# Layer 0's experts: the second half of a block's weights by SyncE's transfer from DRAM, in place of VectorE's copy

## The chip, the cores and the metric

The kernel runs on one core of a Trainium2 chip. The core has five engines with an instruction stream each: TensorE (PE: matmuls and transposes; its weight loads are shown apart as PEld), VectorE (DVE), ScalarE (ACT), GpSimd (POOL) and SyncE (SP), which issues transfers and computes nothing. They meet only at semaphores. An engine runs its stream in order: an instruction that waits holds up all that stand behind it. The metric is the time of one execution on the device, in microseconds.

## The reference

32 sequences of 128 tokens, width 128, go through two layers. Each layer adds a gated cross-attention over 77 context rows (8 heads of 64 in layer 0, 16 heads of 8 in layer 1), and then a gated mixture of experts: a router picks two of eight experts for a token.

```
x = x + tanh(g) * attention(layernorm(x), context)
# experts of layer 0, per token, for its two experts n with weight w_n
h = xn @ Wl1[n] + bl1[n]                 # 128 -> 512
a, b = h[:256], h[256:]
y = (silu(a) * b) @ Wl2[n] + bl2[n]      # 256 -> 128
x = x + tanh(g) * sum_n w_n * y
```

Layer 1's experts are `gelu(x @ w1[n]) @ w2[n]` with 256 hidden columns. All is float32. So a token of layer 0 needs the 128 x 512 matrix `Wl1[n]` of its expert, of which the first 256 columns make the gate and the last 256 the value.

## The kernel before

One list, the plan (made by `order()`), names all tasks of the program. Each engine goes through this list and issues its own part of each task, so the plan sets the order of every stream, SP's too. It has four phases: attention of layer 0, experts of layer 0, attention of layer 1, experts of layer 1; neighbours overlap at their ends.

Routing writes each token's row to a list in DRAM (`x_rows`), sorted by expert, and cuts the list into blocks of 128 rows of one expert: 71 blocks for layer 0 (`BLOCKS[0]`). Tables, worked out by DVE, hold for a block its expert and its first row. `expert_steps` lays the blocks out in steps. In step s PE does `up` of block s - 2, `turn` of block s and `down` of block s - 4:

- `fetch` (SP, L869): a register is loaded from the table, then the block's 128 rows are brought from DRAM into one of eleven buffers (`XR`). Block s + 10 is asked for in step s; it waits until the `up` of block s - 1 has left the buffer. A fetch of the second part of the list also waits for the tables of that part.
- `turn`: PE transposes the block (L1174), ACT copies the result to `xb` (L1379) and then copies the first 256 columns of the expert's weights from `up0`, where all eight experts lie, into one of four buffers of `block_w` (L1386, `WR` = 4). DVE copies the last 256 columns (L1783) behind its own register load (L759).
- `up`: four matmuls (L1185); ACT makes the gate (L1396), DVE the product (`hide`, L1791).
- `down`: two matmuls (L1205), DVE adds the bias (L1807), ACT's queue stores the block to `y_list` (L1405).

Among the steps stand other tasks. SP has the eight `tail` transfers (L839), eight loads of layer 1's weights (L780, two lines of one helper), and the keys of layer 1's first groups: `k1` results are stored (L876) and laid out again by 24 `k_load` transfers (L896), two of them in every second step. At the end come the first queries: `q1` is stored (L879), and three `q_load` (L901) wait for that store. DVE has the tables of the second part, and `places` (L1750 to L1758), which renumbers rows for the gather, in every second step. POOL gathers a token's two results from `y_list` (L1979); the first twelve tiles may be gathered when the first 47 blocks are stored, and DVE adds them to `x_res` (`combine`, L1819). Layer 1's first group then is normalised, transposed and multiplied on PE (L961, L928) between the blocks. The first score of layer 1 (L1007) stands behind the `up` of the last block and waits for the queries.

Of the kernel before, what the change touches and what calls it, by code (L numbers as in the profile page):

```python
# [17 lines left out]
ALU = mybir.AluOpType  # L18
# [12 lines left out]
NSEQ, SEQ, D, NKEY = 32, 128, 128, 77  # L31
# [132 lines left out]
def attention0_steps(tasks):  # L164
    values = value_halves()
    background = [("ctx", i) for i in range(2, CTX_SETS)] + [("weights1",), ("tables", 0)]
    background += [("expert", 0, e) for e in range(NEXP)] + [("tables", 1)]
    for u in range(NSEQ + 4):
        step = []
        more = prepare_attention0_at(u) if u < NSEQ else ([], [], [], [])  # L170
        if u < NSEQ:
            step += [("score0", u)] + more[0] + [("exp0", u)]
        if 0 <= u - 2 < NSEQ:
            step.append(("weigh0", u - 2))
        if u < NSEQ:
            step += [("v0_load", u)] + values[u][:1] + [("divide0", u)] + more[1]
        if 0 <= u - 1 < NSEQ:
            step.append(("turn0", u - 1))
        if u < NSEQ:
            step += values[u][1:] + [("bias0", u)] + more[2]  # L180
        step += more[3] + tasks.get(u, [])
        if background:
            step.append(background.pop(0))
        if u == NSEQ - 1:
            step += [("fetch", i) for i in range(AHEAD)]
        yield step


# [113 lines left out]
def expert_steps(layer, tasks, begun, after):  # L302

    first, n_blocks = FIRST_BLOCK[layer], BLOCKS[layer]
    dense = dense_tasks(range(DENSE_LATE)) if layer == 1 else []
    dense_at = {16 + (n_blocks - 14) * n // len(dense): t for n, t in enumerate(dense)}
    spread_at = {n_blocks - 12 + 2 * n: ("spread", m) for n, m in enumerate(ON_PE if layer == 1 else ())}
    late = [t for u in sorted(tasks) if u >= begun for t in tasks[u]]
    if layer == 0:
        late += [("turns",)] + [("places", g) for g in range(NG)]  # L310
    tails = [t for t in late if t[0] == "tail"]
    late = [t for t in late if t not in tails]
    rest = False
    fetched = AHEAD
    loads, combines = {}, {}
    for b in range(AMONG[layer]):
        begins = FIRST_DONE[layer] + 6 + (8 * b // 5 if layer == 0 else 11 * b // 10)
        loads.setdefault(begins, []).append(("load", layer, b))
        combines.setdefault(begins + 3, []).append(("combine", layer, b))
    begin_after = max(combines) - len(after)  # L320
    if layer == 0:
        begin_after = min(s for s in combines if ("combine", 0, GS - 1) in combines[s]) - after.index([("norm", NG)])
    for s in range(max(max(combines) + 1, n_blocks + 4 + (layer == 0))):
        step = []
        if 0 <= s - 2 < n_blocks:
            step.append(("up", first + s - 2))
        for _ in range(2):
            known = not tails and not any(t[0] in ("rank", "totals", "blocks") for t in late)
            if fetched <= s + AHEAD and fetched < (n_blocks if known else FIRST_BLOCKS[layer]):
                step.append(("fetch", first + fetched))  # L330
                fetched += 1
        if s < n_blocks:
            step.append(("turn", first + s))
        if layer == 0 and 0 <= s - 2 < n_blocks:
            step.append(("hide", s - 2))
        if 0 <= s - 4 < n_blocks:
            step.append(("down", first + s - 4))
        if 0 <= s - 4 - (layer == 0) < n_blocks:
            step.append(("store", first + s - 4 - (layer == 0)))
        if rest:  # L340
            rest = False
            ready = [t for t in late if t[0] == "scatter" and ("rank",) + t[1:3] not in late]
            if ready:
                late.remove(ready[0])
                step.append(ready[0])
        elif s >= 5 and late:
            step.append(late.pop(0))
            if late and late[0] == ("expert_w",):
                step.append(late.pop(0))
            rest = layer == 0 and step[-1][0] != "scatter"  # L350
        for _ in range(2):
            if tails and not any(t[0] in ("rank", "totals") for t in late):
                step.append(tails.pop(0))
        step += loads.get(s, []) + combines.get(s, [])
        if s in dense_at:
            step.append(dense_at[s])
        if s in spread_at:
            step.append(spread_at[s])
        if 0 <= s - begin_after < len(after):
            step += after[s - begin_after]  # L360
        yield step
# [34 lines left out]
def flamingo_two_layers(nc, a, out):  # L396
# [79 lines left out]
    with ExitStack() as stack:  # L476
# [182 lines left out]
        def x_in(i):  # L659
            slot = i % XR  # L660
            return x_norm[:, slot, :] if slot < X_NEAR else x_far[:, slot - X_NEAR, :]
# [81 lines left out]
        def landed(slot, n, ring):  # L743

            return 16 * len(range(slot, max(n, 0), ring))

        def listed(slot, n):

            return landed(slot, min(n, BLOCKS[0]), YR)
# [26 lines left out]
        def _(sync):  # L776
            w = Waits(sync)

            def load(dst, src, name, scattered=False):
                sync.dma_start(dst, src, allow_slow_non_contiguous=scattered).then_inc(sem("in_" + name), 16)  # L780
# [21 lines left out]
                sync.dma_start(x_rows[k][NEXP * REGION:, :], empty_rows[NEXP * P:, :]).then_inc(sem("spare"), 16)  # L802

            values_out = [0, 0]

            def row_register(entry, most):
                return nc.s_assert_within(sync.value_load(entry), 0, most, skip_runtime_bounds_check_because="the table is made of these")

            for t in plan:
# [15 lines left out]
                elif t[0] == "expert":  # L825
                    layer, e = t[1:]
                    if layer == 0:
                        w.wait_ge("split_mm", place["wvo", 1] + 1)
                        w.wait_ge("weights1", 6)
                        load(up0[:, e, :], a["L0_ffn_Wl1"][e], "up0")  # L830
                    else:
                        w.wait_ge("split_mm", place["k0", NG - 1, NH0 - 1] + 1)
                        w.wait_ge("v0_mm", 2 * CTX_BLOCKS)
                        load(up1[:, e, 0, :], a["L1_ffn_w1"][e], "up1")
# [20 lines left out]
                elif t[0] == "fetch":  # L855
# [11 lines left out]
                        w.wait_ge("pv", NSEQ + layer * U1)  # L867
                    r = row_register(row_of[0:1, k, s:s + 1], SLOTS - P)
                    sync.dma_start(x_in(i), x_rows[layer][bass.ds(r, P), :]).then_inc(sem(f"x_in{i % XR}"), 16)  # L869
                elif t[0] == "rest" and t[1] in ("k1", "q1"):  # L870
                    g = t[2]
                    w.wait_ge("split_lo", place[t[1:]] + 1)
# [51 lines left out]
        def _(pe):  # L924
# [135 lines left out]
            for t in plan:  # L1060
# [107 lines left out]
                elif kind == "turn":  # L1168
                    i = t[1]
                    layer = layer_of(i)  # L1170
                    w.wait_ge(f"x_in{i % XR}", landed(i % XR, i + 1, XR))
                    w.wait_ge("prob_t", 2 * (NSEQ + layer * U1))
                    w.wait_ge("xb", i - 1)
                    pe.transpose(banks[:, X_BANK[i % 2], 0:P], x_in(i)[:, 0:D], ident[:, :]).then_inc(sem("x_turned"))  # L1174
                elif kind == "up":
                    i = t[1]
                    layer = layer_of(i)
                    w.wait_ge("block_w_act", min(i + 1, BLOCKS[0]))
                    w.wait_ge("block_w_dve", i + 1)
                    w.wait_ge("exp", 2 * NSEQ)  # L1180
                    w.wait_ge("shifted", NSEQ + layer * U1)
                    w.wait_ge("hidden", hiddens(i - 1))
# [254 lines left out]
        def _(dve):  # L1437
# [14 lines left out]
            for t in plan:  # L1452
# [306 lines left out]
                elif kind == "block_bias":  # L1759
                    k = t[2]  # L1760
                    w.wait_ge("block_bias_mm", k + 1)
                    dve.tensor_copy(block_bias[:, k, :, 0:PART_BLOCKS[0][k]], banks[:, ROUTE_BANK, 0:4 * PART_BLOCKS[0][k]].rearrange("p (q s) -> p q s", q=4)).then_inc(sem("block_bias"))
                elif kind == "turn":
                    i = t[1]

                    _, k, s = of_block(i)
                    layer = layer_of(i)
                    if layer == 1:
                        w.wait_ge(f"y_out{i % YR}", stored(i % YR, i - YR))
                        w.wait_ge(f"x_in{i % XR}", landed(i % XR, i + 1, XR))  # L1770
                        at = i % (2 * YR)
                        dve.scalar_tensor_tensor(result_at[:, at:at + 1], x_in(i)[:, D + 1:D + 2], block_e[:, k, s:s + 1], x_in(i)[:, D:D + 1],
                                                 ALU.not_equal, ALU.add).then_inc(sem("result_at"))
                    at = expert_register(dve, w, i)
                    w.wait_ge(f"in_up{layer}", 16 * NEXP)
                    w.wait_ge("up", i - WR + 1)
                    if layer == 0:
                        w.wait_ge("split_mm", place["k0", NG - 1, NH0 - 1] + 1)
                        w.wait_ge("v0_mm", 2 * CTX_BLOCKS)
                        src = up0[:, :, :].rearrange("p e n -> p (e n)")[:, HID1:]  # L1780
                    else:
                        src = up1[:, :, :, :].rearrange("p e t n -> p (e t n)")
                    dve.tensor_copy(block_w[:, i % WR, 1 - layer, :], src[:, bass.ds(at, HID1)]).then_inc(sem("block_w_dve"))  # L1783
                elif kind == "hide":
                    i = t[1]
                    _, k, n = of_block(i)
# [228 lines left out]
```

## Time and profile before

| | us |
|---|---|
| median of 3 runs | 743.58 |
| lowest, highest | 742.73, 745.8 |
| the profiled execution | 743.01 |
| its span, first to last instruction | 741.3 |
| PE busy (TensorE) | 625.6 (84%) |
| DVE busy (VectorE) | 553.3 (75%) |
| ACT busy, POOL busy | 442.9, 442.3 (60%) |

All below is one profiled execution. Times in it count from the start of the span; 1.7 us of the execution lie outside the span. Layer 0's experts lie at some 240 to 376 us, its attention before, layer 1 behind. Register loads and the issue of transfers are not counted as busy, so SP has no busy share on the page; its stream is seen in the timeline, as SPq, where a row is the issue of a transfer and not its way through memory. "x2" in a timeline joins equal rows, from the start of the first to the end of the last.

### The profile page before, as it was taken

To read this page: it belongs to the slowest core of one execution; us is meant where nothing else is said; L and a number is where in the kernel's file an instruction comes from. 1 tells how busy PE (TensorE), PEld (TensorE's weight loads), DVE (VectorE), ACT (ScalarE), POOL (GpSimd) and SP (SyncE) were. 2 spreads that over 40 slices of the span, in tenths; PEclk is the share of its full clock that TensorE was granted. 3 is DMA by queue.
4 is the path that set the end of the run, shared out by engine and by line. 5 is a ranking of instruction groups with operands and counts; after the bars stand their busy time and mean duration, and the time that the engine had idled before them with its cause. 6 is when DMAs were issued, how large, how long until landed. Compare 5 with 4: busy or idle time off the path is not lost.

```text
span 741.3 us, 16455 instructions
## 1 busy us (share of the span) xinstructions
PE 625.6 (84%) x4501; PEld 566.4 (76%) x4501; DVE 553.3 (75%) x1931; ACT 442.9 (60%) x1275; POOL 442.3 (60%) x658
## 2 busy tenths in 40 slices
PE   6889788888786989789778888889979897789997
PEld 5668677777775979789767777778868787679885
DVE  3368598888876688887788879878897786655784
ACT  2477567867644656557566666756756655434462
POOL 4034347777866643205658778876756668766662
PEclk9999999999986899999899999989999999999999
DMA  9445657444532345345424525525334102423465
GB/s 258 133 122 136 198 163 211 132 130 142 147 98 85 100 129 153 96 106 141 120 81 121 122 72 111 123 57 126 94 71 108 39 17 89 133 86 98 133 185 164
DMA packets 132774, 89.48 MB, mean 121 GB/s; under 512 B 31508, under 2 KB 121780, under 8 KB 132652
## 3 DMA queue, kind: packets, MB, share of 16 engines
q1 hardware_dynamic: 108540, 62.83, 32.4%
q0 software_dynamic: 7904, 17.19, 7.3%
q10 hardware_dynamic: 16240, 8.41, 4.0%
q8 instruction: 38, 0.62, 0.4%
q14 instruction: 52, 0.43, 0.2%
HBM read 50.73 MB, written 39.85 MB: 122 GB/s over the span
## 4 chain that ended last, share of the span: by engine, by line
PE 37%; DVE 26%; ACT 13%; issue 8%; POOL 7%; DMA 3%; SPq 3%; DVEq 2%; ACTq 0%; POOLq 0%
PE banks L1185 7%; PE banks L1048 5%; PE banks L1205 4%; POOL gathered L1979 3%; ACT prob L1317 2%; DVE row_max L1445 2%; PE banks L1226 2%; PE banks L1015 2%; PE banks L928 2%; PE banks L1216 2%; PE banks L1033 2%; PE banks L1107 1%; ACT xm L1310 1%; POOL v_flat L1932 1%; DVE row_max L1492 1%
## 5 line engine op out<-in xcount | busy, mean ns | idle before, releaser
L1970 POOL DMA_INDIRECT x_rows<-xm,row x120 | 120.9, 1007 | 36.2 <-issue 28.9
L1185 PE MATMUL banks<-xb,up 128*128 128x128 f32 x820 | 120.1, 285 | 23.8 <-DVE hidden L1791 11.7
L1185 PEld LDWEIGHTS banks<-xb,up 128*128 128x128 f32 x820 | 106.7, 198 | 35.0 <-issue 13.4
L1979 POOL DMA_INDIRECT gathered<-y_list,row x64 | 62.7, 980 | 55.1 <-DMA y_list<-y_sb 36.9
L1048 PE MATMUL banks<-v_flat,prob_t 128*128 128x108 f32 (+2 forms) x640 | 86.3, 283 | 7.8 <-POOL v_flat L1932 6.4
L1048 PEld LDWEIGHTS banks<-v_flat,prob_t 128*128 128x128 f32 (+1 forms) x640 | 79.3, 197 | 16.1 <-issue 9.5
L1342 ACT ACTIVATE prob_t<-banks 128x512 f32<-128x512 f32 x192 | 73.5, 442 | 28.1 <-PE banks L1015 28.1
L1205 PE MATMUL banks<-down,hidden 128*128 x536 | 83.5, 280 | 1.6 <-DVE y_sb L1809 1.0
L1985 POOL DMA_INDIRECT y_rows<-y_sb,result_at x63 | 60.8, 965 | 30.7 <-issue 12.7
L1932 POOL TENSOR_TENSOR v_flat<-v_raw,row_head 104x64 f32<-104x64 f32 (+1 forms) x128 | 55.9, 465 | 32.5 <-ACT v_raw L1358 32.2
L1205 PEld LDWEIGHTS banks<-down,hidden 128*128 128x128 f32 x536 | 71.8, 195 | 2.2 <-issue 2.2
L1898 POOL TENSOR_TENSOR prob<-prob,inv_sum 128x616 f32<-128x616 f32 x32 | 39.0, 1218 | 55.8 <-DVE inv_sum L1508 55.6
L1396 ACT ACTIVATE gate<-banks,block_bias 128x128 f32<-128x128 f32 x142 | 44.2, 363 | 43.1 <-PE banks L1185 40.1
L1445 DVE TENSOR_REDUCE row_max<-banks 128x8 f32<-128x616 f32 x64 | 50.4, 788 | 11.7 <-PE banks L1007 11.7
L1015 PE MATMUL banks<-ident,prob 128*128 128x128 f32 (+1 forms) x375 | 56.9, 285 | 0.3 <-POOL prob L1898 0.3
L1783 DVE COPY up<-up 128x256 f32 x134 | 42.6, 318 | 16.1 <-issue 9.0
L1791 DVE SCALAR_TENSOR_TENSOR hidden<-banks,block_bias,gate 128x128 f32<-128x128 f32 x142 | 42.9, 344 | 8.5 <-ACT gate L1396 7.4
L1317 ACT ACTIVATE prob<-banks,row_max 128x77 f32<-128x77 f32 x128 | 30.8, 324 | 29.7 <-DVE row_max L1492 29.7
L1033 PE MATMUL banks<-vo_flat,prob_t 128*128 128x128 f32 (+1 forms) x320 | 44.1, 288 | 4.6 <-ACT prob_t L1342 2.4
L1015 PEld LDWEIGHTS banks<-ident,prob 128*128 128x128 f32 (+1 forms) x375 | 46.7, 148 | 1.5 <-POOL prob L1898 0.5
L1358 ACT ACTIVATE v_raw<-banks 128x512 f32<-128x512 f32 x64 | 28.0, 437 | 30.7 <-PE banks L1107 30.7
L1033 PEld LDWEIGHTS banks<-vo_flat,prob_t 128*128 128x128 f32 (+1 forms) x320 | 41.5, 202 | 5.8 <-ACT prob_t L1342 3.5
(251 smaller groups left out, 1664.5 us busy)
## 6 DMA issues: line engine op xcount, KB each, us to landing
vo_flat<-v_rows SPq DMA_DIRECT2D x32, 256.0 KB
x_norm<-x_rows SPq DMA_DIRECT2D x74, 72.0 KB, 1.9
v_rows<-vo SPq DMA_DIRECT2D x38, 128.0 KB
y_list<-y_sb ACTq DMA_DIRECT2D x71, 64.0 KB
x_far<-x_rows SPq DMA_DIRECT2D x60, 72.0 KB, 1.9
q_rows<-up_raw SPq DMA_DIRECT2D x8, 512.0 KB
q_even<-q_rows SPq DMA_DIRECT2D x12, 256.0 KB
q_odd<-q_rows SPq DMA_DIRECT2D x12, 256.0 KB
```

The costliest lines, as they stand in the source:

```text
L1015: done = pe.transpose(banks[0:chunk_rows[c], PT_BANK[k], c % 4 * SEQ:(c % 4 + 1) * SEQ], flat[:, c * P:c * P + chunk_rows[c]], ident[:, :])
L1033: done = pe.matmul(banks[:, O_BANK, 0:D], prob_t[0:rows, b % 2, c, :], vo_flat[0:rows, b % 2, c, :], start=c == 0, stop=c == CHUNKS - 1)
L1048: done = pe.matmul(banks[:, O_BANK, half * width:half * width + cols], prob_t[0:rows, u % 2, c, :], v1_flat[0:rows, first:first + cols], s ...
L1185: done = pe.matmul(banks[:, UP_BANK[i % 2], part * P:(part + 1) * P], block_w[:, i % WR, part // 2, part % 2 * P:(part % 2 + 1) * P], xb[: ...
L1205: done = pe.matmul(banks[:, Y_BANK[i % 2], 0:D], hidden[:, i % HR, half, :], of_expert(flat[:, (2 * layer + half) * D:], i, D), start=half ...
L1317: done = act.activation(prob[:, b % 2, h, :], banks[:, S_BANK[1], h % 4 * NKEY:(h % 4 + 1) * NKEY], ACT.Exp, bias=row_min[:, b % 2, h:h + ...
L1342: act.activation(dst, banks[0:rows, PT_BANK[k], 0:len(chunks) * SEQ], ACT.Copy).then_inc(sem("prob_t"))
L1445: dve.tensor_reduce(m_view, s_view, AX.X, ALU.max).then_inc(sem("row_max"))
L1932: pool.tensor_tensor(v1_rows[0:rows, b % 2, half, chunks[0]:chunks[-1] + 1, :, 0:DK1], v1_raw[0:rows, chunks[0]:chunks[-1] + 1, half, :, : ...
L1970: pool.indirect_dma_start(out=x_rows[layer][:, :], out_offset=bass.IndirectOffsetOnAxis(ap=row[:, n, c:c + 1], axis=0), in_=xm[:, i % 2, j ...
L1979: pool.indirect_dma_start(out=gathered[:, b % GR, n, :], out_offset=None, in_=y_list[0:blocks_of_tile(0, b) * P, :], in_offset=bass.Indire ...
L1985: pool.indirect_dma_start(out=y_rows[:, :], out_offset=bass.IndirectOffsetOnAxis(ap=result_at[:, i % (2 * YR):i % (2 * YR) + 1], axis=0), ...
```

## The change

For layer 0 DVE's copy of the last 256 columns goes, with its register load. In its place stands a task `weights` for SP: a register is loaded from the table `bias_at` (expert times 128, the expert's first row in the weights as a list of rows), and 128 rows of 256 columns, 128 KB, come from the input in DRAM straight into `block_w`. Blocks 0 to 3 are asked for behind the first ten fetches, block s + 3 in step s ahead of that step's fetch. The task waits until the `up` of block j - 4 has left the buffer and until the rows of block j have landed, since both use one semaphore; PE's `up` waits for 16 counts more of it. The stay of all experts in `up0` is loaded with its first 256 columns alone.

```diff
--- before.py
+++ after.py
         if u == NSEQ - 1:
             step += [("fetch", i) for i in range(AHEAD)]
+            step += [("weights", i) for i in range(WR)]
...
         if 0 <= s - 2 < n_blocks:
             step.append(("up", first + s - 2))
+        if layer == 0:
+            step += [("weights", j) for j in (s + WR - 1,) if WR <= j < n_blocks]
...
+        def rows_in(i):
+
+            return landed(i % XR, i + 1, XR) + landed(i % XR, min(i, BLOCKS[0]), XR)
...
+            weight_rows = a["L0_ffn_Wl1"].rearrange("e d n -> (e d) n")
...
-                        load(up0[:, e, :], a["L0_ffn_Wl1"][e], "up0")
+                        load(up0[:, e, 0:HID1], a["L0_ffn_Wl1"][e][:, 0:HID1], "up0")
...
+                elif t[0] == "weights":
+                    i = t[1]
+                    _, k, s = of_block(i)
+                    w.wait_ge("bias_of", 2 * k + 1)
+                    w.wait_ge(f"x_in{i % XR}", rows_in(i))
+                    w.wait_ge("up", i - WR + 1)
+                    w.wait_ge("split_mm", place["k0", NG - 1, NH0 - 1] + 1)
+                    w.wait_ge("v0_mm", 2 * CTX_BLOCKS)
+                    r = row_register(bias_at[0:1, k, s:s + 1], (NEXP - 1) * D)
+                    sync.dma_start(block_w[:, i % WR, 1, :], weight_rows[bass.ds(r, D), HID1:]).then_inc(sem(f"x_in{i % XR}"), 16)
...
                     w.wait_ge("block_w_act", min(i + 1, BLOCKS[0]))
-                    w.wait_ge("block_w_dve", i + 1)
+                    if layer == 0:
+                        w.wait_ge(f"x_in{i % XR}", rows_in(i) + 16)
+                    w.wait_ge("block_w_dve", i + 1 - BLOCKS[0])
...
-                elif kind == "turn":
+                elif kind == "turn" and t[1] >= BLOCKS[0]:
                     i = t[1]
 
                     _, k, s = of_block(i)
-                    layer = layer_of(i)
...
                     at = expert_register(dve, w, i)
-                    w.wait_ge(f"in_up{layer}", 16 * NEXP)
+                    w.wait_ge("in_up1", 16 * NEXP)
                     w.wait_ge("up", i - WR + 1)
-                    if layer == 0:
-                        w.wait_ge("split_mm", place["k0", NG - 1, NH0 - 1] + 1)
-                        w.wait_ge("v0_mm", 2 * CTX_BLOCKS)
-                        src = up0[:, :, :].rearrange("p e n -> p (e n)")[:, HID1:]
-                    else:
-                        src = up1[:, :, :, :].rearrange("p e t n -> p (e t n)")
-                    dve.tensor_copy(block_w[:, i % WR, 1 - layer, :], src[:, bass.ds(at, HID1)]).then_inc(sem("block_w_dve"))
+                    src = up1[:, :, :, :].rearrange("p e t n -> p (e t n)")
+                    dve.tensor_copy(block_w[:, i % WR, 0, :], src[:, bass.ds(at, HID1)]).then_inc(sem("block_w_dve"))
```

The change puts instructions into SP's stream and takes them from DVE's. On SP, among the loads of layer 1's keys, there stood before, from a fetch over a pair of `k_odd` loads to the next fetch (`TENSOR_LOAD` is the register load, `ISA` the work on the register, `x_far` a fetch's buffer):

```order
L869 DMA x_far<-x_rows0 128x144
L896 DMA k_odd<-k_rows1 8x16x77 x2
L807 TENSOR_LOAD row_of [waits up]
L869 ISA
L869 DMA x_far<-x_rows0 128x144
```

At the same place there stands now (`up1` is the tensor in whose second half `block_w` lies):

```order
L877 DMA x_far<-x_rows0 128x144
L914 DMA k_odd<-k_rows1 8x16x77 x2
L815 TENSOR_LOAD bias_at [waits up,x_in1]
L887 ISA
L887 DMA up1<-in_L0_ffn_Wl1_dram 128x256
L815 TENSOR_LOAD row_of
L877 ISA
L877 DMA x_far<-x_rows0 128x144
```

Between the pair of loads and the fetch stands a block's weights; it is so ahead of every fetch from block 10 on. At the end of the stage, on SP, there stood before, from the last fetch to the queries of layer 1:

```order
L807 TENSOR_LOAD row_of [waits up]
L869 ISA
L869 DMA x_norm<-x_rows0 128x144
L879 DMA q_rows0<-up_raw 128x2x512 [waits split_lo]
L901 DMA q_even<-q_rows0 32x4x512 [waits q_staged]
L901 DMA q_even<-q_rows0 32x4x512 x2
```

There stands now, with the weights of blocks 67 to 70:

```order
L815 TENSOR_LOAD bias_at [waits up,x_in1]
L887 ISA
L887 DMA up1<-in_L0_ffn_Wl1_dram 128x256
L897 DMA q_rows0<-up_raw 128x2x512 [waits split_lo]
L815 TENSOR_LOAD bias_at [waits up,x_in2]
L887 ISA
L887 DMA up1<-in_L0_ffn_Wl1_dram 128x256
L919 DMA q_even<-q_rows0 32x4x512 [waits q_staged]
L919 DMA q_even<-q_rows0 32x4x512 x2
L815 TENSOR_LOAD bias_at [waits up,x_in3]
L887 ISA
L887 DMA up1<-in_L0_ffn_Wl1_dram 128x256
```

The weights of block 68 now stand behind the store of the queries' product, which waits for DVE (`split_lo`), and those of blocks 69 and 70 behind the load of the queries, which waits for that store to land. On DVE, in a step with `places`, there stood before, from the last row of `places` to the bias of the block (`hidden` is the product, `y_sb` the block's result):

```order
L1756 TENSOR_REDUCE row_by<-passed 128x8
L1758 TENSOR_TENSOR row<-row_x,row_by 128x2x4
L759 TENSOR_LOAD expert_of
L1783 ISA
L1783 COPY up<-up 128x256
L1791 SCALAR_TENSOR_TENSOR hidden<-banks,block_bias,gate 128x128 x2
L1801 TENSOR_LOAD bias_at
L1807 ISA
L1807 TENSOR_TENSOR y_sb<-banks,down_bias 128x128
```

There stands now:

```order
L1776 TENSOR_REDUCE row_by<-passed 128x8
L1778 TENSOR_TENSOR row<-row_x,row_by 128x2x4
L1804 SCALAR_TENSOR_TENSOR hidden<-banks,block_bias,gate 128x128 x2
L1814 TENSOR_LOAD bias_at
L1820 ISA
L1820 TENSOR_TENSOR y_sb<-banks,down_bias 128x128
```

The register load and the copy of the weights are gone, and the rest stands in the same order.

## Rows read from the trace of the kernel before

**Rows 1.** Windows: us, busy of PE, PEld, DVE, ACT, POOL; clock, DMA share, GB/s.
```profile
240.00:376.30 136.30, 118.79 (x961) 114.74 (x961) 108.61 (x427) 83.29 (x297) 57.42 (x70) 0.95 0.46 123
302.00:356.00 54.00, 44.63 (x378) 43.14 (x378) 44.34 (x170) 31.79 (x116) 11.81 (x13) 1.00 0.46 115
356.00:376.30 20.30, 18.17 (x131) 17.11 (x130) 14.73 (x53) 12.94 (x42) 12.53 (x14) 0.84 0.54 146
```

**Rows 2.** Chain of waits, 220 to 400 us: start, us, what.
```profile
310.94 0.30 DVEq L759
...
314.94 0.31 DVEq L759
...
329.04 0.89 PE banks L1185 x8
...
330.49 0.89 PE banks L1185 x8
```

**Rows 3.** Groups by line, 235 to 376 us: busy, mean ns, idle before.
```profile
L1783 DVE COPY up<-up 128x256 f32 x71 | 22.9, 323 | 13.6 <-issue 8.2 <-PE banks L1185 3.3
```

**Rows 4.** SP's timeline, first fetches: start, us, line, how many.
```profile
227.60 4.49 SPq L869 DMA_DIRECT2D x_norm<-x_rows  x6
237.63 3.70 SPq L869 DMA_DIRECT2D x_far<-x_rows  x5
```

**Rows 5.** SP's timeline, 336 to 355 us, fetches and `k_odd` loads.
```profile
336.09 1.15 SPq L869 DMA_DIRECT2D x_norm<-x_rows  x2
337.29 1.42 SPq L896 DMA_DIRECT2D k_odd<-k_rows  x2
339.70 1.19 SPq L869 DMA_DIRECT2D x_far<-x_rows  x2
...
354.44 1.15 SPq L869 DMA_DIRECT2D x_norm<-x_rows  x2
```

**Rows 6.** SP's waits, 266 to 356 us: total us, times, longest.
```profile
SPq L807 <- PE banks L1185: 8.6, 15, 2.4
SPq L876 <- DVE up_raw L1459: 1.4, 1, 1.4
```

**Rows 7.** SP's timeline, a load of layer 1's weights between fetches.
```profile
281.00 0.33 SPq L869 DMA_DIRECT2D x_far<-x_rows  x1
281.38 0.42 SPq L780 DMA_DIRECT2D up<-in_L_ffn_w_dram  x1
282.28 0.33 SPq L869 DMA_DIRECT2D x_far<-x_rows  x1
```

**Rows 8.** DMA issues, 240 to 376 us (last: us to landing).
```profile
up<-in_L_ffn_w_dram SPq DMA_DIRECT2D x8, 128.0 KB, 2.3
```

**Rows 9.** SP's timeline, fetches 22 and 23.
```profile
264.30 2.11 SPq L869 DMA_DIRECT2D x_norm<-x_rows  x2
```

**Rows 10.** Timeline, PE's first up.
```profile
241.41 2.06 PE L1185 MATMUL banks<-xb,up 128*128 128x128 f32 x8
```

**Rows 11.** Timeline of PE and its weight loads (PEld), idle in brackets.
```profile
269.31 1.13 PE L1185 MATMUL banks<-xb,up 128*128 128x128 f32 x8 [1.69 <-DVE hidden L1791]
...
348.55 0.97 PEld L1185 LDWEIGHTS banks<-xb,up 128*128 128x128 f32 x8
...
354.65 1.27 PE L1185 MATMUL banks<-xb,up 128*128 128x128 f32 x8 [2.74 <-DVE hidden L1791]
...
358.90 1.83 PEld L1185 LDWEIGHTS banks<-xb,up 128*128 128x128 f32 x8
```

**Rows 12.** Timeline around layer 1's first queries and first score.
```profile
361.75 0.74 PE L928 MATMUL banks<-xt_h,w_h 128*128 128x512 f32 x1
...
364.49 0.39 SPq L879 DMA_DIRECT2D q_rows<-up_raw  x1
...
367.42 2.06 SPq L901 DMA_DIRECT2D q_even<-q_rows  x3
...
376.33 0.52 PE L1007 MATMUL banks<-k_even,q_even 96*128 96x308 f32 x2
```

More of the change, by code:

```diff
@@ L1170, in _ @@
                     layer = layer_of(i)
-                    w.wait_ge(f"x_in{i % XR}", landed(i % XR, i + 1, XR))
+                    w.wait_ge(f"x_in{i % XR}", rows_in(i))
                     w.wait_ge("prob_t", 2 * (NSEQ + layer * U1))
@@ L1762, in _ @@
                     dve.tensor_copy(block_bias[:, k, :, 0:PART_BLOCKS[0][k]], banks[:, ROUTE_BANK, 0:4 * PART_BLOCKS[0][k]].rearrange("p (q s) -> p q s", q=4)).then_inc(sem("block_bias"))
-                elif kind == "turn":
+                elif kind == "turn" and t[1] >= BLOCKS[0]:
                     i = t[1]
                     _, k, s = of_block(i)
-                    layer = layer_of(i)
[L1768 to L1773, printed above, removed]
+                    w.wait_ge(f"y_out{i % YR}", stored(i % YR, i - YR))
+                    w.wait_ge(f"x_in{i % XR}", rows_in(i))
+                    at = i % (2 * YR)
+                    dve.scalar_tensor_tensor(result_at[:, at:at + 1], x_in(i)[:, D + 1:D + 2], block_e[:, k, s:s + 1], x_in(i)[:, D:D + 1],
+                                             ALU.not_equal, ALU.add).then_inc(sem("result_at"))
                     at = expert_register(dve, w, i)
-                    w.wait_ge(f"in_up{layer}", 16 * NEXP)
+                    w.wait_ge("in_up1", 16 * NEXP)
                     w.wait_ge("up", i - WR + 1)
-                    if layer == 0:
-                        w.wait_ge("split_mm", place["k0", NG - 1, NH0 - 1] + 1)
-                        w.wait_ge("v0_mm", 2 * CTX_BLOCKS)
-                        src = up0[:, :, :].rearrange("p e n -> p (e n)")[:, HID1:]
-                    else:
-                        src = up1[:, :, :, :].rearrange("p e t n -> p (e t n)")
-                    dve.tensor_copy(block_w[:, i % WR, 1 - layer, :], src[:, bass.ds(at, HID1)]).then_inc(sem("block_w_dve"))
+                    src = up1[:, :, :, :].rearrange("p e t n -> p (e t n)")
+                    dve.tensor_copy(block_w[:, i % WR, 0, :], src[:, bass.ds(at, HID1)]).then_inc(sem("block_w_dve"))
                 elif kind == "hide":
```

## Prediction

> **What bounds the kernel now.** I read the page's busy times first: TensorE (PE) leads over the span, but that is an average over four phases. The windows that cut the span by stage come next. The change lives in layer 0's experts, 240 to 376 us; there PE is busy 118.8 of 136.3 us and VectorE (DVE) 108.6 [rows 1], so neither is full. The chain of waits says who holds up whom: from 306 to 318 us it runs over DVE, its register loads for a block's copy (L759) and the bookkeeping of `places`, which stands in every second step: two blocks every 4.0 us (314.94 - 310.94). From 327 us it runs over PE at 1.45 us a block (330.49 - 329.04) [rows 2]. So DVE bounds a part of the stage, and the copies that the change removes (71 of 0.32 us, and about 8 us of issue gaps before them [rows 3]) lie there. Were that all, the change would gain.
>
> The timeline of SyncE (SP) is the view that decides. SP is never counted as busy, so the page hides it. With nothing to wait for, a fetch (a register loaded from the table, then a transfer) costs SP (4.49 - 0.33)/5 = 0.83 us in one place and (3.70 - 0.33)/4 = 0.84 in another [rows 4]. From 336 to 355 us SP does two fetches and a pair of `k_odd` loads every 3.6 us (339.70 - 336.09; the five pairs to 354.44 take 18.4), while PE needs 2 x 1.45 = 2.9 us for these two blocks [rows 2, 5]. SP falls behind PE by 0.7 us per pair of blocks, and nobody sees it since fetches run ten blocks ahead. From 266 to 356 us SP waits for others only 8.6 + 1.4 = 10.0 us [rows 6].
>
> **What the change removes.** On DVE, one register load and one copy per block: 22.9 us of copies and up to 8.2 of issue gaps [rows 3]. Of this only the stretch where DVE leads is worth anything. The window 302 to 327 us has some 12 blocks at 2.0 us instead of 1.45, so the removal could give at most 12 x 0.55 = 6.6 us there, and perhaps 2 more before 300 us. ScalarE's own copy stays as it was, and so do PE's instructions.
>
> **What it adds.** SP gets 71 transfers of 128 KB, each with its own register load, in one queue with the 71 fetches, eight tails, eight loads of layer 1's weights, 24 `k` loads and the rest. No row shows such a transfer. Its nearest row is the fetch, the same instruction pair and 128 partitions: 0.83 us. From below: a load of layer 1's weights, 128 KB without a register load, lengthens the distance of two fetches from 0.83 to 1.28 us (282.28 - 281.00), so 0.45 [rows 7]. From above: after a `k_odd` pair the next fetch starts 1.0 us later (339.70 - 337.29 - 1.42) where 0.5 is usual, so a register load behind a transfer of another shape can cost 0.5 more: 1.33. A gain is excluded, since each is one more instruction in a queue that runs in order. I take 0.83.
>
> The transfer lands 2.3 us after issue, as those of 128 KB do [rows 8]. It is asked for when block j - 4 has left its buffer. At 1.45 us a block that leaves 4 x 1.45 - 0.97 (one up by its weight loads [rows 11]) = 4.8 us, and SP needs 0.5 + 2.3. So the latency is covered by about 2 us, as long as SP is on time. It is not.
>
> Work it from fetch 23, which SP issues at 266.08 (the second of the pair at 264.30 [rows 9]), to the last fetch, block 70, at 355.26 (the second of the pair at 354.44 [rows 5]): 89.2 us. Between them stand 47 new transfers, blocks 17 to 63: 47 x 0.83 = 39.0 us. SP can give up its 10.0 us of waits. The stretch becomes 89.2 - 10.0 + 39.0 = 118.2 us, that is **29.0 us more**. With two weights, two fetches and a `k` pair SP needs 3.6 + 1.66 = 5.3 us for two blocks, against 4.0 that DVE and 2.9 that PE ask for. What DVE saves is therefore not seen.
>
> Before the stretch: block 0's weights are queued behind ten fetches, the tenth at 237.63 + 3 x 0.84 = 240.15, so they are issued at about 241.0 and land at 243.3. The first up starts then instead of at 241.41 [rows 10], 1.9 us late. DVE's missing copies give about as much back by 266 us; I count nothing for both, and 0.8 for block 16's transfer ahead of fetch 23.
>
> After the stretch: PE no longer waits for the gather chain as it does around 354 us [rows 11], since the chain is set by block 46 and has run ahead. The queries' store waits for PE's own work two blocks before; then come block 68's weights, the three loads of the queries, which wait 2.9 us for the store to land (367.42 - 364.49) and take 2.06 [rows 12], and only then blocks 69 and 70. From fetch 70: block 63's up at +1.5, PE through with it (0.97) at +2.5, the queries stored 2.7 later as now (364.49 - 361.75: PE's product and its two halves on ScalarE and DVE) at +5.2, loaded from +8.1 to +10.2, block 69's weights issued at +11.1 and landed at +13.4, block 70's up ended 2.4 later at +15.8, the first score of layer 1 at +17.3. Before it stood at +21.1 (376.33 - 355.26 [rows 5, 12]). So 3.8 us come back.
>
> Sum: 29.0 + 0.8 - 3.8 = +26.0 us. The rest, the 365 us of the span behind 376.3, starts from the end of the blocks and keeps its length. The profiled execution took 743.0 us (span 741.3 and 1.7 around it; the median of the runs is 743.6): 743.0 + 26.0 = **769 us**, 3.5% slower. The ends of the price give: at 0.45, 47 x 0.45 = 21.2, so 11.2 + 0.4 - 3.8 = +7.8, 751 us; at 1.33, 62.5, so 52.5 + 1.3 - 3.8 = +50, 793 us. I hold to the row of the same kind.
>
> The DMA engines are no bound: 71 x 128 KB = 9.3 MB over a stage of 162 us are 57 GB/s; at the stage's present ratio, a share of 0.46 for 123 GB/s [rows 1], that is 0.21 beside 0.46 x 136/162 = 0.39: an estimate of 0.60.
>
> **Rivals.** *Faster: SP keeps up.* If the register load ran beside the transfer before it, or the issue cost SP little, DVE's relief would show: 6.6 us up to 327 us, 2 before, and the gathers, which start when block 46 is stored, move by as much. 743.0 - 8.6 = 734 us. Against it stands the even 3.6 us of SP [rows 5] and 0.83 between fetches that wait for nothing [rows 4]; for it only that a transfer of data itself costs an engine nothing. The switch is at a price of about 10.0/47 = 0.21 us a transfer: above it SP's waits don't hold them. The Trainium skill's "DMA: Bandwidth & Descriptors", section "Issuing engines are not separate DMA queues", says that the time to initiate a transfer is usually small relative to the transfer. By that rule this rival would hold; here the trace does not agree: a fetch's 0.83 us on SP stand beside 2.3 from issue to landing for 128 KB [rows 4, 8].
>
> *No change.* SP is short by a little, and DVE's 8.6 us pay for it: needs a price of 0.21 + 8.6/47 = 0.39, below the lowest row. 743.
>
> *Slower, but little.* The new transfer costs as a load without register work, 0.45: 751.
>
> *Slower still: the clock.* PE would stand idle some 2.2 us in every 5.3 (3.6 between the weights around a `k` pair, less 1.45). In the rows an idle of 1.69 us before 269.31 was followed by an up of 1.13 us, at the full clock; one of 2.74 before 354.65 by ups whose weight loads took 1.83 us instead of 0.97 (mean granted clock 0.84 from 356 to 376) [rows 1, 11]: the lower of the clock's two levels, 1.2 GHz. There two blocks take twice 2.9 = 5.8 us, above SP's 5.3: 0.5 x 12 pairs = 6 us more, 775 us. The Trainium skill's "TensorE: Matmul & The Clock Gate", section "HAM oscillation — how this bites in real kernels", shows a kernel whose short bursts between waits for transfers run at the low clock again and again; whether 2.2 us of idle do this no row here settles.
>
> **Chances.** Forecast (SP bound, 0.83): 0.70. Slower with the clock: 0.10. Slower by little: 0.09. Faster: 0.07. No change: 0.04. Measurement tells 0.5%, 3.7 us, from no change. So slower 0.89, same 0.04, faster 0.07. The likeliest case's own range, with 0.75 to 0.93 for a transfer (0.93 is the fetch and the 0.09 by which a 128 KB load's issue is longer [rows 7]), is 765 to 774; the range to hold 8 in 10 takes in the clock's case, with room for a dearer transfer (782 is a price of 1.1), and most of the cheap price's: 754 to 782.
>
> **What would show it.** In the changed profile: SP between 266 and some 385 us with next to no waits and an even 5.3 us per two blocks around the `k` loads; PE's ups waiting for transfers, two blocks close together and then a gap; PE busy share of 302 to 380 us near 0.55 to 0.6 instead of 0.83; DVE with fewer copies and more idle; the first score of layer 1 near 402 us; and 365 us from there to the end. I am wrong if SP shows long waits for PE (then the issue is cheap), if PE's ups wait for DVE or ScalarE there, or if the stage ends before 385 us.

## The result, and the profile after

The changed kernel takes 783.66 us (median of 10 runs, 781.39 to 789.68), the kernel before 742.78 in the same runs (739.91 to 746.77): a ratio of 1.056, 95% interval 1.0527 to 1.0593. It is slower by 40.9 us. The forecast was slower by 26, 769 us, between 754 and 782; the time lies 1.7 us above that. The execution profiled after took 785.12 us, with a span of 783.4.

First the windows of the changed kernel (columns as in [rows 1]):

```profile
302.00:380.00 78.00, 55.12 (x401) 51.54 (x400) 37.28 (x142) 33.78 (x122) 15.98 (x17) 0.93 0.49 135
269.90:396.00 126.10, 90.02 (x642) 84.13 (x642) 58.86 (x226) 55.15 (x200) 29.82 (x37) 0.91 0.50 138
```

PE is busy 55.12 of 78.00 us from 302 to 380 us, a share of 0.71, and DVE 0.48; before, from 302 to 356 us, they had 0.83 and 0.82 [rows 1]. Nobody is full; somebody is waited for. The forecast was 0.55 to 0.6 for PE, so this sign was missed. The 401 matmuls took 55.12/401 = 137 ns each, at a granted clock of 0.93; before, at 1.00, it was 44.63/378 = 118 ns. At 118 ns the share would be 0.61. What PE waits for, from 266 to 396 us (total us, times, longest):

```profile
PE banks L1205 <- issue: 24.3, 16, 3.2
PE banks L1205 <- ACT up L1406: 7.0, 9, 1.1
PE banks L1205 <- DMA up<-in_L_ffn_Wl_dram: 2.1, 1, 2.1
PE banks L1205 <- DVE hidden L1804: 0.9, 1, 0.9
```

Before, PE's `up` waited for DVE. That is gone (0.9 us). What came is "issue", a name for idle time whose end the profile cannot put down to anyone. Here it is the arrival of a block's weights: the experiment without transfers, below, has 1.2 us of it. The 7.0 us for ScalarE's copy (2.0 before, from 266 to 376 us) are a smaller part; the prediction had named such waits as a sign of being wrong. They don't set the stage's length, since SP, as shown below, waits for nobody. PE's timeline shows the beat that was forecast, two blocks close together and then a gap:

```profile
328.45 1.13 PE L1205 MATMUL banks<-xb,up 128*128 128x128 f32 x8 [2.25 <-issue]
...
330.21 1.13 PE L1205 MATMUL banks<-xb,up 128*128 128x128 f32 x8
...
334.04 1.36 PE L1205 MATMUL banks<-xb,up 128*128 128x128 f32 x8 [2.15 <-issue]
```

The beat comes from SP. This is its timeline over two blocks and a pair of `k` loads, which answers to [rows 5]; L887 is a block's weights:

```profile
331.64 0.34 SPq L887 DMA_DIRECT2D up<-in_L_ffn_Wl_dram  x1
332.47 0.34 SPq L877 DMA_DIRECT2D x_norm<-x_rows  x1
333.37 0.33 SPq L887 DMA_DIRECT2D up<-in_L_ffn_Wl_dram  x1
334.18 0.33 SPq L877 DMA_DIRECT2D x_norm<-x_rows  x1
334.56 1.42 SPq L914 DMA_DIRECT2D k_even<-k_rows  x2
336.98 0.34 SPq L887 DMA_DIRECT2D up<-in_L_ffn_Wl_dram  x1
```

One round takes 336.98 - 331.64 = 5.34 us; before it took 3.6. A weight transfer therefore costs SP (5.34 - 3.6)/2 = 0.87 us, with an issue of only 0.33 to be seen; the rest is its register work and the gaps around it. From 269.9 to 396 us the view of SP's waits has no row at all, where [rows 6] had 10.0 us.

Three more rows, of SP's and PE's timelines, give the ends of the stretches that the prediction cut: fetch 23, fetch 70, and layer 1's first score (before: [rows 5, 9, 12]).

```profile
269.90 0.33 SPq L877 DMA_DIRECT2D x_norm<-x_rows  x1
...
395.97 0.33 SPq L877 DMA_DIRECT2D x_norm<-x_rows  x1
...
419.01 0.52 PE L1025 MATMUL banks<-k_even,q_even 96*128 96x308 f32 x2 [0.56 <-DVE hidden L1804]
```

| term | forecast | measured |
|---|---|---|
| up to fetch 23 | +0.8 | 269.90 - 266.08 = +3.8 |
| fetch 23 to fetch 70 | 118.2, so +29.0 | 126.07, before 89.2: +36.9 |
| fetch 70 to the first score | 17.3, so -3.8 | 419.01 - 395.97 = 23.0, before 21.1: +2.0 |
| up to the first score | +26.0 | 419.01 - 376.33 = +42.7 |
| from there to the end of the span | 0 | 364.4, before 365.0: -0.6 |

All three terms are larger than forecast. The experiments first ask whether SP's queue is the cause at all, and then take the terms one by one.

### The profile page after: what moved, and what is told of

It is laid out like the page before. It is cut to its first block, busy times and chain, and to the rows that moved or that the text cites. A ratio compares the mean times of both kernels' runs of the same rounds, so it can differ in the third digit from the quotient of the medians.

```text
span 783.4 us, 16593 instructions
## 1 busy us (share of the span) xinstructions
PE 644.1 (82%) x4501; PEld 582.1 (74%) x4501; DVE 533.9 (68%) x1860; ACT 443.0 (57%) x1275; POOL 441.1 (56%) x658
## 4 chain that ended last, share of the span: by engine, by line
PE 42%; DVE 19%; ACT 13%; issue 10%; POOL 6%; SPq 5%; DMA 3%; ACTq 1%; DVEq 0%; POOLq 0%
PE banks L1205 12%; PE banks L1225 5%; PE banks L1066 4%; POOL gathered L1992 2%; DVE row_max L1465 2%; ACT prob L1337 2%; PE banks L1246 2%; PE banks L946 2%; SPq L853 2%; PE banks L1051 2%; PE banks L1236 2%; PE banks L1033 1%; DMA v_rows<-vo 1%; PE banks L1009 1%; PE banks L1192 1%
## 5 line engine op out<-in xcount | busy, mean ns | idle before, releaser
L1205 PE MATMUL banks<-xb,up 128*128 128x128 f32 x820 | 130.2, 301 | 49.5 <-issue 31.2
L1205 PEld LDWEIGHTS banks<-xb,up 128*128 128x128 f32 x820 | 114.8, 211 | 63.6 <-issue 44.8
L1225 PE MATMUL banks<-down,hidden 128*128 x536 | 86.7, 288 | 1.9 <-DVE y_sb L1822 1.8
L1225 PEld LDWEIGHTS banks<-down,hidden 128*128 128x128 f32 x536 | 75.7, 204 | 2.3 <-issue 2.3
L1051 PE MATMUL banks<-vo_flat,prob_t 128*128 128x128 f32 (+1 forms) x320 | 47.2, 301 | 4.4 <-ACT prob_t L1362 2.4
L1051 PEld LDWEIGHTS banks<-vo_flat,prob_t 128*128 128x128 f32 (+1 forms) x320 | 44.3, 214 | 5.6 <-ACT prob_t L1362 3.4
L1481 DVE TENSOR_TENSOR k_t<-banks,k_t 128x308 fp32r<-128x308 f32 x64 | 29.6, 464 | 21.1 <-ACT k_t L1298 21.1
```

What stands on the lines that cost most here:

```text
L1051: done = pe.matmul(banks[:, O_BANK, 0:D], prob_t[0:rows, b % 2, c, :], vo_flat[0:rows, b % 2, c, :], start=c == 0, stop=c == CHUNKS - 1)
L1205: done = pe.matmul(banks[:, UP_BANK[i % 2], part * P:(part + 1) * P], block_w[:, i % WR, part // 2, part % 2 * P:(part % 2 + 1) * P], xb[: ...
L1225: done = pe.matmul(banks[:, Y_BANK[i % 2], 0:D], hidden[:, i % HR, half, :], of_expert(flat[:, (2 * layer + half) * D:], i, D), start=half ...
```

## Experiments

**No transfers (e1_relief).** What DVE's missing copies are worth without SP's price.

```diff
-            step += [("weights", j) for j in (s + WR - 1,) if WR <= j < n_blocks]
+            pass
...
-                        w.wait_ge(f"x_in{i % XR}", rows_in(i) + 16)
+                        w.wait_ge(f"x_in{i % XR}", rows_in(i) + 16 * (i < WR))
```

> The changed kernel without its transfers: only blocks 0 to 3 have their second half loaded, and the later blocks use what lies in those four buffers (wrong weights for most blocks). DVE's copies stay away, SP's stream is that of the kernel before plus four transfers. Theory SP (SP's in-order stream is what costs the 41 us): 743 - 8.6 = 734 us, range 728 to 742, since DVE's copies bound only some 12 to 16 blocks. Rival (something else in the change costs the time, such as the new wait of PE's up or the missing half of the stay in DRAM): above 750 us.

Measured: 730.14 us (ratio 0.9835, 0.98 to 0.987). Most blocks here use another expert's weights for the second half. DVE's relief alone is worth 12.3 us, and the whole loss, some 53 us from here, comes from the 67 transfers left out. What PE waits for, from 266 to 366 us:

```profile
PE banks L1205 <- DVE hidden L1804: 2.1, 1, 2.1
PE banks L1205 <- ACT up L1406: 1.8, 2, 1.0
PE banks L1205 <- issue: 1.2, 3, 0.5
```

Before, from 266 to 376 us, the first of these was:

```profile
PE banks L1185 <- DVE hidden L1791: 11.0, 10, 2.7
```

Of these 11.0 us, 8.9 are gone. Only 4.8 of the 11.0 lay between 302 and 327 us, so DVE held PE up in more of the stage than the forecast looked at. Its 8.6 us for DVE's relief were too few by 3.7; where the other 3.4 of the 12.3 come from is not shown.

**DVE's copies put back (e2_both).** The copies go into memory that is not used otherwise.

```diff
+                    dst = up0[:, i % WR, HID1:] if layer == 0 else block_w[:, i % WR, 0, :]
+                    dve.tensor_copy(dst, src[:, bass.ds(at, HID1)]).then_inc(sem("block_w_dve"))
...
-                    w.wait_ge("block_w_dve", i + 1 - BLOCKS[0])
+                    w.wait_ge("block_w_dve", i + 1)
```

> The changed kernel with DVE's 71 copies and register loads put back (they copy the first half into an unused part of up0), and PE waits for both. Theory SP: SP needs 5.3 us for two blocks with a pair of k loads and 3.4 without, DVE at most 4.0, so the time is that of the changed kernel, 784 us, range 780 to 790: the relief of DVE was worth nothing there. Rival (DVE's relief pays a part, so SP costs more than 41 us): 790 to 797 us.

Measured: 781.87 us (ratio 1.0544, 1.0479 to 1.0609), the same as the changed kernel. The same window of both, 302 to 380 us, has 47.41 us of DVE here and 37.28 there, and the same PE:

```profile
302.00:380.00 78.00, 55.58 (x396) 52.42 (x396) 47.41 (x171) 34.16 (x124) 15.09 (x15) 0.91 0.50 134
```

Ten microseconds of DVE's time in 78 are worth nothing while SP sets the beat. This answers the question where the expected gain went: it is real (e1) and lies wholly under SP's rounds.

**A fixed source (e3_static).** The transfer stays, its register load goes.

```diff
-                    r = row_register(bias_at[0:1, k, s:s + 1], (NEXP - 1) * D)
-                    sync.dma_start(block_w[:, i % WR, 1, :], weight_rows[bass.ds(r, D), HID1:]).then_inc(sem(f"x_in{i % XR}"), 16)
+                    sync.dma_start(block_w[:, i % WR, 1, :], weight_rows[0:D, HID1:]).then_inc(sem(f"x_in{i % XR}"), 16)
```

> The changed kernel with a fixed source, expert 0 (wrong weights for most blocks), so that a transfer needs no register load on SP. Theory SP: a transfer then costs SP about 0.45 us instead of 0.87; 64 of them stand ahead of the queries' store, 64 x 0.42 = 27 us less: 757 us, range 750 to 764. Rival (the transfer's way through memory or its landing is what PE waits for): no change, 780 to 788 us.

Measured: 764.42 us (ratio 1.029, 1.0256 to 1.0324), 0.4 above the range given. SP's rounds, between two pairs of `k` loads (L886 is the weights):

```profile
329.03 0.40 SPq L886 DMA_DIRECT2D up<-in_L_ffn_Wl_dram  x1
330.12 0.34 SPq L877 DMA_DIRECT2D x_far<-x_rows  x1
330.55 0.38 SPq L886 DMA_DIRECT2D up<-in_L_ffn_Wl_dram  x1
331.40 0.34 SPq L877 DMA_DIRECT2D x_far<-x_rows  x1
331.79 1.41 SPq L913 DMA_DIRECT2D k_even<-k_rows  x2
333.31 0.39 SPq L886 DMA_DIRECT2D up<-in_L_ffn_Wl_dram  x1
```

A round of two blocks takes 333.31 - 329.03 = 4.28 us instead of 5.34, 0.53 less for each transfer. Between two fetches without `k` loads it is 331.40 - 330.12 = 1.28 us, where the changed kernel has 334.18 - 332.47 = 1.71: 0.43 less. From fetch 23 (267.56) to fetch 70 (372.57) it is 105.0 us, 21.1 less for 47 transfers, on average 0.45. So the register load, with the work on the register, is about half of a transfer's 0.87. The first score comes 23.7 us earlier, counted from the first fetch. In the profiled execution, the slowest of its four, 4.5 us of that are lost again behind the first score (368.9 us to the end instead of 364.4); I did not find out why.

**Small transfers (e4_tiny).** The same instructions, 4 KB instead of 128 KB.

```diff
+                    if i < WR:
                         sync.dma_start(block_w[:, i % WR, 1, :], weight_rows[bass.ds(r, D), HID1:]).then_inc(sem(f"x_in{i % XR}"), 16)
+                    else:
+                        sync.dma_start(block_w[:, i % WR, 1, 0:8], weight_rows[bass.ds(r, D), HID1:HID1 + 8]).then_inc(sem(f"x_in{i % XR}"), 16)
```

> The changed kernel with transfers of 8 columns (4 KB) instead of 256 (128 KB) from block 4 on, register loads as before (the other 248 columns stay those of blocks 0 to 3). Theory SP: the instructions on SP are the same, so 784 us, range 777 to 788; of the 7.5 us by which some issues on SP are longer than usual, a part may go. Rival (memory: 9.3 MB more, or the landing): 745 to 760 us.

Measured: 782.36 us (ratio 1.0536, 1.0502 to 1.057). The DMA issues from 270 to 396 us (KB each, us to landing), and two rows of SP's timeline:

```profile
up<-in_L_ffn_Wl_dram SPq DMA_DIRECT2D x47, 4.0 KB, 1.5
```

```profile
331.37 0.34 SPq L890 DMA_DIRECT2D up<-in_L_ffn_Wl_dram  x1
...
336.71 0.34 SPq L890 DMA_DIRECT2D up<-in_L_ffn_Wl_dram  x1
```

The transfers land in 1.5 us (median), and SP's round is 336.71 - 331.37 = 5.34 us as before. Fetch 23 to fetch 70 takes 396.00 - 270.06 = 125.9 us, in the changed kernel 126.07. Neither the bytes nor the way through memory is the cause; the memory rival falls.

**The queries moved behind the last weights (e5_end).** For the term at the end of the stage.

```diff
+            late = [("rest", ("q1", 0)), ("q_load", 0)] if ("rest", ("q1", 0)) in plan else [("rest", "q1", 0), ("q_load", 0)]
+            at = plan.index(("weights", BLOCKS[0] - 1))
...
+            mine = [t for t in plan[:at + 1] if t not in late] + late + plan[at + 1:]
-            for t in plan:
+            for t in mine:
```

> The changed kernel, with the store and the loads of layer 1's first queries moved behind block 70's weights in SP's stream alone. Theory (the end of the stage is 5.8 us later than forecast because blocks 69 and 70 ask for their weights only behind the queries' store and loads): block 70's weights are issued about 404 instead of 409 us, the first score comes at about 413 instead of 419: 779 us, 4 to 6 less than the changed kernel. Rival (the queries, now asked for later, hold up the first score as long): no change, 784 us.

Measured: 779.84 us (ratio 1.0535, 1.05 to 1.057). The gain of 3.8 us against the changed kernel is about what the two intervals can still tell apart; the trace shows its place. From fetch 70 to the first score it is now 413.96 - 394.98 = 19.0 us instead of 23.0, and the score now waits for the queries:

```profile
413.96 0.88 PE L1029 MATMUL banks<-k_even,q_even 96*128 96x308 f32 x2 [4.29 <-DMA q_even<-q_rows]
```

**The first weights earlier (e6_start).** For the term at the start: the weights of blocks 0 to 3 behind four fetches.

```diff
-            step += [("fetch", i) for i in range(AHEAD)]
+            step += [("fetch", i) for i in range(WR)]
             step += [("weights", i) for i in range(WR)]
+            step += [("fetch", i) for i in range(WR, AHEAD)]
```

> The changed kernel with the weights of blocks 0 to 3 asked for behind four fetches instead of ten. Theory SP: the first up comes some 5 us earlier if the tables allow, at the least the 2.1 us by which it was late; but from fetch 10 on SP's stream is the same and runs without waits, so that fetch 23 moves by at most 1 us and the time stays, 783 us, range 780 to 786. Rival (the late first up is carried through the stage): 2 to 4 us less, 780.

Measured: 784.38 us (ratio 1.0574, 1.053 to 1.0619), no change. Counted from the first fetch (229.09 here, 228.18 in the changed kernel), the first up comes 242.17 - 229.09 = 13.1 us later instead of 15.3, so the late first up is gone. Fetch 23 comes 270.14 - 229.09 = 41.0 later instead of 41.7. SP's work is the same, and so is the time.

**ScalarE copies both halves (e7_act_all).** The version that e1 points to: DVE's relief without SP's price.

```diff
-                        act.activation(block_w[:, i % WR, 0, :], up0[:, :, :].rearrange("p e n -> p (e n)")[:, bass.ds(at, HID1)],
+                        act.activation(block_w[:, i % WR, :, :], up0[:, :, :].rearrange("p e n -> p (e n)")[:, bass.ds(at, TWOH0)].rearrange("p (t n) -> p t n", t=2),
```

> No transfers: ScalarE copies all 512 columns of a block's weights in one instruction, DVE none. Theory (SP was the whole cost, DVE's relief is worth 12 us as in the kernel without transfers): the copy of 512 columns takes ScalarE about 0.2 us more than 0.42, 71 x 0.2 = 14 us of ScalarE in 136, most of it in its idle time: 733 us, range 728 to 739. Rival (ScalarE becomes the bound, since the copy stands between two gates): 743 us or more.

Measured: 732.57 us (ratio 0.9889, 0.9847 to 0.9931): 8.5 us less than the kernel before in the same runs (741.08), and faster than both kernels. The group of ScalarE's copies from 235 to 380 us, and three rows of ScalarE's timeline:

```profile
L1403 ACT ACTIVATE up<-up 128x512 f32 x71 | 45.3, 638 | 0.4 <-issue 0.2
```

```profile
313.14 0.64 ACT L1403 ACTIVATE up<-up 128x512 f32 x1
313.92 0.63 ACT L1413 ACTIVATE gate<-banks,block_bias 128x128 f32<-128x128 f32 x2
314.43 0.28 ACT L1396 ACTIVATE xb<-banks 128x128 f32<-128x128 f32 x1
314.59 0.64 ACT L1403 ACTIVATE up<-up 128x512 f32 x1
```

512 columns take 0.64 us, 256 took 0.42, so the second half costs 0.21 us on ScalarE where DVE paid 0.32 and a register load. The round is 314.59 - 313.14 = 1.45 us, PE's own, and ScalarE has hardly anything left in it, so a next addition there should be seen; e8 is one.

**The transfers on ScalarE's queue (e8_actq).** The same 71 transfers and register loads, issued behind the gates of the block that leaves the buffer.

```diff
+                        for j in (i + WR,) if i + WR < BLOCKS[0] else ():
...
+                            r = nc.s_assert_within(act.value_load(bias_at[0:1, k, s:s + 1]), 0, (NEXP - 1) * D, skip_runtime_bounds_check_because="the table is made of these")
+                            act.dma_start(block_w[:, j % WR, 1, :], a["L0_ffn_Wl1"].rearrange("e d n -> (e d) n")[bass.ds(r, D), HID1:]).then_inc(sem(f"x_in{j % XR}"), 16)
```

> The changed kernel with the same 71 transfers and register loads issued by ScalarE, each behind the gates of the block that leaves the buffer, instead of by SP. Theory (a transfer with its register load costs the issuing engine about 0.85 us, whichever it is): ScalarE has some 0.3 to 0.5 us to spare in 1.45 us per block where PE leads, so 0.4 to 0.5 us more per block, 71 x 0.45 = 32 us against the 730 us without transfers: 762 us, range 745 to 780, SP with waits as in the kernel before. Rival (SP alone is expensive, ScalarE issues it beside its work): 728 to 740 us.

Measured: 750.73 us (ratio 1.0127, 1.0088 to 1.0166). ScalarE's timeline over one block and into the next:

```profile
312.36 0.34 ACTq L1420 DMA_DIRECT2D up<-in_L_ffn_Wl_dram  x1
312.75 0.28 ACT L1388 ACTIVATE xb<-banks 128x128 f32<-128x128 f32 x1 [0.26 <-issue]
313.17 0.42 ACT L1395 ACTIVATE up<-up 128x256 f32 x1
313.19 0.34 ACTq L1429 DMA_DIRECT2D y_list<-y_sb  x1
313.63 0.63 ACT L1412 ACTIVATE gate<-banks,block_bias 128x128 f32<-128x128 f32 x2
314.13 0.34 ACTq L1420 DMA_DIRECT2D up<-in_L_ffn_Wl_dram  x1
```

A block takes ScalarE 314.13 - 312.36 = 1.77 us, 0.32 above PE's 1.45. 71 x 0.32 = 23 us on e1's 730 make 753: near the measured time. SP's waits for PE are back (26.1 us from 235 to 385). ScalarE paid the rest out of its idle time: from 245 to 385 us its gates waited 34.3 us for PE in e1, and wait 3.9 here, 0.43 less per block. The price goes with the engine that issues; ScalarE had room for some of it, SP for little.

## Why the prediction was wrong

**Right: who binds, and by what mechanism.** The step on which all rests, that SP's in-order stream has no room for one more instruction pair per block, holds: SP's waits are gone, the round of 5.3 us came out as 5.34, PE waits in pairs for arriving weights, and e2 and e4 leave neither DVE's relief nor the transfer's bytes a part in it. The first up, forecast for 243.3, stood at 243.53. The 365 us behind the first score kept their length. The rule that initiating a transfer is usually small relative to the transfer (the Trainium skill, "DMA: Bandwidth & Descriptors", section "Issuing engines are not separate DMA queues") did not hold here: in e4 a transfer landed 1.5 us after its issue, and its price on SP was still 0.87.

**Wrong: the size of the sum.** 26.0 us were forecast up to the first score, 42.7 came. Each of the three terms was mis-sized: the stretch by 7.9 us, its end by 5.8, its start by 3.0.

*Before the stretch, "I count nothing for both, and 0.8": 3.8.* The prediction set DVE's missing copies against the late first up. Neither had much of a say: with DVE's copies put back (e2) fetch 23 comes 267.53 - 225.24 = 42.3 us behind the first fetch, in the changed kernel 41.7. Up to fetch 23 stand 17 new transfers, 17 x 0.87 = 14.8 us, and in the kernel before SP had as much in waits for PE between 240 and 266 us:

```profile
SPq L807 <- PE banks L1185: 14.8, 13, 2.1
```

They look like cover, but cannot all be used: SP still waits 2.0 us for PE between 240 and 269.9, as a buffer is free only when PE has left it, and 1.0 us went into one long issue (a weight transfer of 1.28 instead of 0.33 at 261.36); another 0.6 is only that the first fetch stood 0.6 later in this execution. e6 moves the first up forward by some 2 us and wins 0.7 of the 3.8, and nothing in the time. e3, with the first up nearly as late but cheaper transfers, has fetch 23 at 267.56 - 228.96 = 38.6 us behind the first fetch, where the kernel before has 38.5 and the changed one 41.7. So the term is SP's work, and it had to be summed like the rest.

*The stretch, 29.0: 36.9.* The price was 0.87 and not 0.83: 47 x 0.04 = 1.9 us. The remaining 6.0 lie outside the usual rounds. These (21 plain ones of 1.70, 12 with a `k` pair of 3.62, 8 with a weight load of layer 1 of 2.18, four with tails of 3.69 and two with stores of 3.63) add up to 118.6 us. The measured 126.07 holds 7.5 us more. That is 1.5 more than 6.0, since the forecast's sum with 0.87, 120.1, already carried 1.5 of such excess from the kernel before. The five longest of the single issues that took longer than usual stand in this timeline of SP:

```profile
273.87 0.96 SPq L877 DMA_DIRECT2D x_norm<-x_rows  x1
...
298.77 1.78 SPq L787 DMA_DIRECT2D up<-in_L_ffn_w_dram  x1
...
315.30 0.78 SPq L877 DMA_DIRECT2D x_far<-x_rows  x1
...
356.40 3.25 SPq L894 DMA_DIRECT2D k_rows<-up_raw  x4
...
383.59 0.60 SPq L887 DMA_DIRECT2D up<-in_L_ffn_Wl_dram  x1
```

Against the usual 0.33, 0.42, 0.33, 1.83 and 0.33 they are 4.1 us longer together; the other 3.4 us are spread in small amounts over many rounds, and their cause is open. It is no accident of one trace: in e2, e4, e5 and e6, with all transfers issued, the stretch took 124.7 to 126.3 us, though the long issues stand elsewhere. The kernel before has such issues too (0.91 instead of 0.33 at 289.55), but there SP had waits in which they could go unseen. With SP's waits at zero, nothing takes them up.

*After the stretch, -3.8: +2.0.* The chain of steps was right, the durations were not. The rows of SP and PE:

```profile
396.86 4.79 SPq L887 DMA_DIRECT2D up<-in_L_ffn_Wl_dram  x4
401.70 1.41 SPq L897 DMA_DIRECT2D q_rows<-up_raw  x1
403.68 0.35 SPq L887 DMA_DIRECT2D up<-in_L_ffn_Wl_dram  x1
406.61 1.28 SPq L919 DMA_DIRECT2D q_even<-q_rows  x3
408.51 1.28 SPq L887 DMA_DIRECT2D up<-in_L_ffn_Wl_dram  x2
```

```profile
413.60 2.05 PE L1205 MATMUL banks<-xb,up 128*128 128x128 f32 x8 [4.78 <-issue]
...
416.29 1.27 PE L1205 MATMUL banks<-xb,up 128*128 128x128 f32 x8
```

The queries' store stands 401.70 - 395.97 = 5.7 us behind fetch 70 (forecast 5.2: +0.5). Their load follows 4.9 us after it instead of 2.9 (+2.0). Block 69's weights are asked for 1.9 us behind that load, not 3.0 (-1.1). PE's up starts 413.60 - 408.51 = 5.1 us later, not 2.3 (+2.8): three query loads of 256 KB went out just ahead of these weights, and the forecast had taken the time to landing of loads without such transfers ahead of them. From this up to the first score it is 5.4 us instead of 3.9 (+1.5); of these, 0.9 are that PE, after 4.78 us of idle time, ran the up at its lower clock, 1.2 GHz (granted clock 0.50 from 413.5 to 415.7 us; 2.05 us instead of 1.13). Together 5.7 us, what was missed. The wait for landing is not one for the weights' own bytes: in e4, with 4 KB, the up comes 412.40 - 407.64 = 4.8 us behind the issue:

```profile
412.40 2.05 PE L1208 MATMUL banks<-xb,up 128*128 128x128 f32 x8 [4.27 <-issue]
```

e5, which takes the queries out of the way, gives 4.0 us back; why the store took 4.9 us to land is open.

The sum fails at a lower price too. For 0.45 it gave a stretch of 89.2 + 11.2 = 100.4 us, 17.3 behind it and 751 in all. e3, with 1.28 - 0.83 = 0.45 in a plain round, took 105.0, then 396.11 - 372.57 = 23.5, and 764 in all. So the stretch and its end were mis-sized apart from the price.

**The rivals.** *Faster* and *no change* fall with the result: SP, with its waits at zero, does not keep up, and e1 shows that its transfers are the loss. *Slower by little* needed a price of 0.45; e3 shows that this is about what a transfer without register work costs. *The clock*: PE's gaps of 2.0 to 3.2 us did lower the granted clock, to 0.91 from 269.9 to 396 us, and some ups behind such a gap ran at 1.36 or 2.05 us instead of 1.13, but not all: the one at 328.45 stood behind 2.25 us and took 1.13. With the short bursts at the low clock that the Trainium skill shows ("TensorE: Matmul & The Clock Gate", section "HAM oscillation — how this bites in real kernels") this trace agrees in part. In the stretch it did not lengthen the stage, for SP did not wait for PE once; only at the end, where PE was the last in the chain, did it cost about 1 us.

## What to carry to other kernels

An engine that issues transfers has a budget like any other, though the profile counts none of it as busy. Price its instruction pairs by the distance of two issues that wait for nothing, add them up, and compare the sum with the time per block of the engine that leads. Where the sum comes out above, the engine's slack is gone, and then everything in its stream has to be counted: the start, every longer issue, and what stands in the queue ahead of the last transfers. Before moving work from a compute engine to a transfer, look whether another compute engine can take it: here ScalarE, by making one copy 512 columns wide instead of 256, got 8.5 us where the transfer lost 41.

## What the runs showed of the hardware that was not expected

- A transfer of 4 KB costs SP what one of 128 KB costs: a round of 5.34 us with either, an issue of 0.34. About half of the price of 0.87 is the register load with the work on the register (0.45).
- SP's long issues fall together with loads in the queue q8, which the profile calls "instruction". The queue's row for 269.9 to 396 us:

```profile
q8 instruction: 6, 0.10, 0.4%
```

  The six loads of some 16 KB start at about 273.3, 298.5, 314.5, 336.6, 357.8 and 382.9 us, their packets take 1 to 1.6 us each, and all but the fourth overlap one of the five long issues above. In e2 the two longest single issues of the stretch (1.08 us at 294.67, 1.09 at 314.14) have such a load beside them too. That the one causes the other is not shown: no run changed these loads.
- ScalarE's copy of 512 columns takes 0.64 us, that of 256 takes 0.42: twice the work for half as much again.
- The same transfer with its register load added 0.32 us to a block on ScalarE and 0.87 on SP, because ScalarE had idle time per block to take some 0.43 more (e8).
